# Two low parts one unit sooner between the layers, and one low part moved from GpSimd to VectorE

## The chip, the cores and the metric

The kernel runs on the 8 cores of one Trainium2 chip. Every core runs the same program on its own data: core 2b takes the first half of the positions of image b, core 2b+1 the second half, and nothing is exchanged. The metric is the device time in microseconds (us) of the slowest core.

## What is computed

Two attention layers over images of shape (4, 256, 64, 64); hw = 4096 positions. All 1x1 convolutions are products over the channels.

```python
def layer0(x):                       # q, k, v have 64 channels
    energy = einsum('bcn,bcm->bnm', q, k)
    att = softmax(energy.reshape(b, hw * hw)).reshape(b, hw, hw)   # one softmax over all 4096 x 4096
    out = conv1x1(einsum('bcm,bmn->bcn', v, att), Wo, bo)
    return gamma * out + x
def layer1(x):                       # q, k have 32 channels, v has 256
    energy = einsum('bdi,bdj->bij', q, k)
    attention = softmax(energy, axis=-1)
    return gamma * einsum('bcj,bij->bci', v, attention) + x
```

## The kernel before

TensorE multiplies in a rounded 32-bit format (fp32r). To keep precision, many operands are split into a high part (the rounded value) and a low part (value minus rounded value), and the products of both are added. Making high parts is a copy; making low parts is a subtraction that needs the high part ready.

**First layer.** The positions are cut into 8 chunks of 512 columns (NC = 8) and each chunk into 16 blocks of 128x1024 energies, 128 blocks in all (BLOCKS), numbered i. For a block, TensorE makes the energies (L565), VectorE moves them out of the accumulators and takes their maximum (`evacuate0`, L1189), ScalarE takes the exponential (`exp0`, L909), some engine rounds it to `phi` (L917 on ScalarE, L1103 on GpSimd, L1245 on VectorE), some engine makes the low part `plo` (L1261 on VectorE, L1109 on GpSimd), and TensorE multiplies both by the values (`attend0`, L584). Moving out runs 19 blocks ahead (AHEAD), so the last block is moved out when VectorE's own loop is at i = 108. LAST is 109. Up to there, low parts alternate: even blocks on GpSimd, odd ones on VectorE (`lo_on_pool`). From block 109 on all low parts are VectorE's and the high parts go round ScalarE, GpSimd and VectorE (`hi_on`). `phi` and `plo` have four slots, so a high part of block i also waits until TensorE has finished block i-4.

When the last chunk's maxima are in, TensorE turns them (L575), and VectorE makes the chunk's negated maximum (`negate_max`, L1199). The exponential of block 112, the first of the last chunk, waits for it. In VectorE's order it stands behind the low part of block 109; behind it stand `neg_all` (L1269) and the low part of block 110. Between the blocks at the end TensorE also does output projections (L604). SyncE loads the input again into `xs` for the second layer, place by place, as soon as the last block that used the place has its low part (L472); block 108 used place 1.

**Between the layers** the input of the second layer is projected, chunk by chunk. `project_qk1(n)` on TensorE (L693) makes queries and keys, ScalarE rounds them (L965, L967), and VectorE makes their low parts (`low_qk1`, L1163). `project_values1(n)` (L711) makes the values in four tiles t; ScalarE rounds them (L979), and the low part is made by GpSimd for n in 1, 3, 5, 6 (L1115) and by VectorE for the others (`low_values1`, L1306). Between the tiles TensorE makes 32 "units", energies of 128x512 (`first_unit`, L667); VectorE takes a row maximum of each (`reduce_unit`, L1293). Unit k is number i = k mod 4 of key chunk j = k div 4. Units use two banks of the accumulators in turn, so that unit k waits until VectorE has reduced unit k-2. Unit 4j also waits until the low parts of keys of chunk j are made. The sixth chunk, n = 5 (NC - 3), has units 20 to 25 behind its tiles, one behind each of the first two and two behind each of the others, and `project_qk1(7)` behind the first tile. Units 26 to 31 stand in chunk 6.

VectorE's order between the layers is written out by hand: for every chunk it reduces two units, then makes the low parts of the values n-1 (if they are its own) and of queries and keys n+1, then reduces two more. In chunk 5 that is unit 20, unit 21, `low_values1(4)`, `low_qk1(6)`, unit 22, unit 23, `low_qk1(7)`. After unit 31, `split_rows` (first instruction L1346) makes the row maxima, TensorE turns them (L739), and the first energies of the second layer (L746) follow. The second layer is 4 query chunks of 16 steps.

Of the kernel before, what the change touches and what calls it, by code (L numbers as in the profile page):

```python
# [38 lines left out]
NC = N // BANK  # L39
# [8 lines left out]
BLOCKS = NC * U0  # L48
# [8 lines left out]
AHEAD = RING - 2  # L57
# [30 lines left out]
LAST = BLOCKS - AHEAD  # L88


def v1_bank(n):

    return 2 if n % 2 else 6
# [13 lines left out]
def lo_on_pool(i):  # L107


    return 0 < i < BLOCKS - AHEAD and i % 2 == 0  # L110


def values_on_pool(n):

    return n in (1, 3, 5, 6)
# [85 lines left out]
def build(nc, x, weights, wo0, percol, ident_d, out):  # L201
    ctx = ExitStack()
    with ctx:
# [219 lines left out]
        def lo_done(i):  # L423

            count = len([j for j in range(i + 1) if lo_on_pool(j) == lo_on_pool(i)])
            return (lo_pool if lo_on_pool(i) else lo_dve), count
# [76 lines left out]
        def _(pe):  # L503
# [194 lines left out]
            def project_values1(n):  # L698
# [9 lines left out]
                for t in range(TPC):  # L708
                    for w, xp in parts1:
                        for k in range(CT):  # L710
                            last = mm(ps[:, v1_bank(n) + t // 2, (t % 2) * C:(t % 2 + 1) * C],  # L711
                                      xp[:, n % XBUF, k, t * P:(t + 1) * P],
                                      w[:, WV1 + k * C:WV1 + (k + 1) * C],
                                      start=w is w1_hi and xp is xhi and k == 0,
                                      stop=xp is xlo and k == CT - 1)
                    if t == TPC - 1:
                        last.then_inc(p1_v, 1)
                    done = sum(sum(FIRST_UNITS[m]) for m in range(n)) + sum(FIRST_UNITS[n][:t])
                    for k in range(done, done + FIRST_UNITS[n][t]):
                        j, i = divmod(k, TPC)  # L720
                        if i == 0:

                            pe.wait_ge(p1_lo, j + 1)
                        first_unit(i, j)
                    if n == NC - 3 and t == 0:
                        project_qk1(NC - 1)
                    if n == NC - 1 and t == 0:
                        turn_rows(0, 4)
                    if n == NC - 1 and t == 2:
                        pe.wait_ge(rows_in, 1)  # L730
                        pe.wait_ge(unit_free, UNITS)
                        pe.wait_ge(ones_set, 16)
                        energies1(0, 0)
# [124 lines left out]
        def _(act):  # L858
# [111 lines left out]
            def round_values1(n):  # L970

                act.wait_ge(p1_v, n + 1)
                values = ps[:, v1_bank(n):v1_bank(n) + 2, :].rearrange("p k (t c) -> p (k t) c", c=C)
                if values_on_pool(n):
                    for last in [m for m in range(n) if values_on_pool(m) and m // 2 % 2 == n // 2 % 2]:

                        act.wait_ge(*values_done(last))
                    nc.scalar.copy(v1raw(n), values)
                nc.scalar.copy(v1(n * TPC, TPC)[:, :, 0, :], values).then_inc(p1_vhi, 1)  # L979
# [77 lines left out]
        def _(pool):  # L1057
# [38 lines left out]
            for i in range(BLOCKS):  # L1096
                if hi_on(i) == ON_POOL:
                    pool.wait_ge(s0_exp, i + 1)
                    if i >= SLOTS:

                        pool.wait_ge(s0_av, i - SLOTS + 1)
                    settled(pool)
                    nc.gpsimd.tensor_scalar(phi[:, i % SLOTS, :], ring(i), 1.0, 0.0,  # L1103
                                            ALU.mult, ALU.add).then_inc(hi_pool, 1)
                if lo_on_pool(i):

                    pool.wait_ge(*lo_done(i - 1))
                    pool.wait_ge(*hi_done(i))
                    nc.gpsimd.tensor_tensor(plo[:, i % SLOTS, :], ring(i), phi[:, i % SLOTS, :].bitcast(F32),  # L1109
                                            ALU.subtract).then_inc(lo_pool, 1)  # L1110
# [41 lines left out]
        def _(dve):  # L1152
# [137 lines left out]
            def reduce_unit(k):  # L1290
                dve.wait_ge(unit_energy, k + 1)
                j, i = divmod(k, TPC)
                nc.vector.tensor_reduce(first_neg[:, i, j:j + 1], ps[:, i % 2, :], AX.X, ALU.max,  # L1293
                                        negate=True).then_inc(unit_free, 1)
# [8 lines left out]
            def low_values1(n):  # L1303
                dve.wait_ge(p1_vhi, n + 1)
                values = v1(n * TPC, TPC)
                nc.vector.tensor_tensor(values[:, :, 1, :], ps[:, v1_bank(n):v1_bank(n) + 2, :].rearrange(  # L1306
                    "p k (t c) -> p (k t) c", c=C), values[:, :, 0, :].bitcast(F32), ALU.subtract).then_inc(p1_vlo, 1)
# [10 lines left out]
            def low_qk1(n):  # L1318

                dve.wait_ge(p1_hi, n + 1)  # L1320
                if n < QC:
                    low(qs[D1:2 * D1, cols(n)], ps[0:D1, 4 + n % 2, :], bqk1[0:D1, :], qs[0:D1, cols(n)])
                low(ks[2 * D1:K1, cols(n)], ps[2 * D1:K1, 4 + n % 2, :], bqk1[2 * D1:K1, :],
                    ks[D1:2 * D1, cols(n)]).then_inc(p1_lo, 1)

            low_qk1(0)
            for n in range(NC):
                for i in range(TPC):
                    if i == 2 and n + 1 < NC:
                        if n >= 1 and not values_on_pool(n - 1):  # L1330
                            low_values1(n - 1)
                        if n + 2 < NC:
                            low_qk1(n + 1)
                    reduce_unit(n * TPC + i)
                if n == NC - 3:

                    low_qk1(NC - 1)
# [174 lines left out]
```

## Time and profile before

| | |
|---|---|
| median of 3 runs | 616.75 us (615.26 to 616.76) |
| the profiled execution, its own time | 616.62 us |
| its span on the slowest core (5) | 614.8 us |
| spans of the eight cores | 610.6 to 614.8 us |
| busy on core 5: TensorE, VectorE, ScalarE, GpSimd | 578.5, 496.7, 490.1, 279.3 us |

The span is the time from the first to the last instruction of a core; the profiled execution's own time is 1.8 us more than its slowest span. "Busy" counts compute instructions only. The granted TensorE clock is a share of full speed: 1.00 is 2.4 GHz and 0.50 is 1.2 GHz, and a value in between is a mean over a stretch with both.

### The profile page before, as it was taken

What the parts mean: (1) busy time and instruction counts of PE and PEld (TensorE: products, weight loads), DVE (VectorE), ACT (ScalarE), POOL (GpSimd) and SP (SyncE); (2) the same over time, 40 slices, a digit from 0 to 9 for tenths busy, and PEclk for the clock granted to TensorE, in tenths of its full rate; (3) what the DMA queues carried; (4) which work ended last, traced back from release to release, by engine and by line L of the source; (5) the groups of instructions that cost most, each with busy time, mean ns of one, the idle gap of its engine ahead of it and who ended that gap; (6) DMA issues with size and microseconds to landing.
All of it is one profiled execution on the core that took longest, in us unless ns stands there. A gap on an engine that the chain in (4) does not pass through costs nothing.

```text
span 614.8 us, 7122 instructions; the slowest of 8 cores (610.6 to 614.8 us)
## 1 busy us (share of the span) xinstructions
PE 578.5 (94%) x2510; PEld 452.6 (74%) x2510; DVE 496.7 (81%) x626; ACT 490.1 (80%) x666; POOL 279.3 (45%) x126
## 2 busy tenths in 40 slices
PE   4998999999999999997999989999999999998996
PEld 3776777777777777774667877778788878886885
DVE  3898999999999999999888759886766778765334
ACT  4986999999999999999969435556788868884662
POOL 0862466656566665654349515966466500000000
PEclk9999999999999999999999979999999999998999
DMA  8200000000000000008000000000000002002000
GB/s 244 84 2 1 0 1 0 3 0 1 0 2 0 1 0 1 1 0 254 22 2 1 1 1 0 2 0 1 1 18 0 2 0 52 35 18 51 1 1 35
DMA packets 5494, 12.89 MB, mean 21 GB/s; under 512 B 1362, under 2 KB 1618, under 8 KB 5458
## 3 DMA queue, kind: packets, MB, share of 16 engines
q1 hardware_dynamic: 5458, 12.43, 7.1%
q8 instruction: 20, 0.33, 0.2%
q14 instruction: 16, 0.13, 0.1%
HBM read 10.29 MB, written 2.11 MB: 20 GB/s over the span
## 4 chain that ended last, share of the span: by engine, by line
PE 51%; ACT 30%; issue 9%; DVE 7%; POOL 2%; DMA 1%; SPq 0%; DVEq 0%; POOLq 0%
PE ps L759 28%; ACT phi L917 14%; ACT xs L909 6%; ACT ring_values L909 5%; PE ps L746 5%; PE ps L658 4%; PE ps L515 3%; ACT prob L909 3%; PE ps L711 3%; PE ps L565 2%; PE ps L584 2%; PE ps L604 2%; DMA xs<-x_in 1%; PE ps L667 1%; PE ps L693 1%
## 5 line engine op out<-in xcount | busy, mean ns | idle before, releaser
L1382 DVE TENSOR_TENSOR plo<-prob,phi 128x1024 fp32r<-128x1024 f32 x64 | 89.9, 1404 | 34.0 <-ACT prob L1038 34.0
L584 PE MATMUL ps<-phi,v_low 128*128 128x512 f32 x256 | 107.0, 418 | 10.9 <-POOL plo L1109 7.7
L1029 ACT ACTIVATE phi<-ps 128x1024 fp32r<-128x1024 f32 x64 | 65.7, 1027 | 63.8 <-PE ps L746 63.5
L565 PE MATMUL ps<-ks,qs 128*128 128x512 f32 x256 | 102.4, 400 | 0.9 <-DVE v_low L1163 0.8
L584 PE MATMUL ps<-plo,v_low 128*128 128x512 f32 x256 | 100.9, 394 | 0.0
L565 PE MATMUL ps<-v_low,qs 128*128 128x512 f32 x256 | 100.6, 393 | 0.0
L1149 POOL TENSOR_TENSOR att<-att,prob 128x1024 f32<-128x1024 f32 x30 | 74.0, 2467 | 39.8 <-DVE plo L1382 39.5
L1299 DVE TENSOR_REDUCE unit_neg<-ps 128x1 f32<-128x1024 f32 x48 | 58.7, 1223 | 37.8 <-PE ps L658 37.5
L584 PEld LDWEIGHTS ps<-phi,v_low 128*128 128x128 f32 x256 | 48.0, 188 | 36.3 <-POOL plo L1109 18.5
L759 PE MATMUL ps<-phi,v_low 128*128 128x512 f32 x256 | 70.2, 400 | 4.1 <-DVE att L1444 1.9
L1109 POOL TENSOR_TENSOR plo<-xs,phi 128x1024 fp32r<-128x1024 f32 x21 | 50.6, 2412 | 43.4 <-DVE plo L1261 27.5
L759 PE MATMUL ps<-phi,v_high 128*128 128x512 f32 x256 | 69.7, 396 | 0.0
L1038 ACT ACTIVATE prob<-ps 128x1024 f32<-128x1024 f32 x64 | 65.3, 1020 | 0.0
L1189 DVE TENSOR_SCALAR_CACHE_REDUCE ring_values<-ps 128x1024 f32<-128x1024 f32 x50 | 60.4, 1219 | 4.2 <-PE ps L565 3.4
L1109 POOL TENSOR_TENSOR plo<-ring_values,phi 128x1024 fp32r<-128x1024 f32 x20 | 48.3, 2415 | 31.5 <-DVE plo L1261 18.9
L759 PEld LDWEIGHTS ps<-phi,v_low 128*128 128x128 f32 x256 | 48.5, 191 | 16.6 <-ACT phi L1029 4.8
L1189 DVE TENSOR_SCALAR_CACHE_REDUCE xs<-ps 128x1024 f32<-128x1024 f32 x48 | 58.2, 1219 | 3.1 <-PE ps L565 2.4
L909 ACT ACTIVATE ring_values<-ring_values,neg_max 128x1024 f32<-128x1024 f32 x50 | 58.0, 1161 | 1.4 <-DVE neg_max L1199 1.4
L565 PEld LDWEIGHTS ps<-ks,qs 128*128 128x128 f32 x256 | 48.0, 187 | 14.3 <-DVE v_low L1163 1.6
L909 ACT ACTIVATE xs<-xs,neg_max 128x1024 f32<-128x1024 f32 x48 | 55.7, 1161 | 0.6 <-DVE neg_max L1199 0.6
L759 PEld LDWEIGHTS ps<-phi,v_high 128*128 128x128 f32 x256 | 48.0, 188 | 10.9
L565 PEld LDWEIGHTS ps<-v_low,qs 128*128 128x128 f32 x256 | 48.1, 188 | 10.7
(149 smaller groups left out, 1159.3 us busy)
## 6 DMA issues: line engine op xcount, KB each, us to landing
xs<-x_in SPq DMA_DIRECT2D x16, 512.0 KB, 5.3
y_out<-xs SPq DMA_DIRECT2D x8, 256.0 KB, 2.1
att<-z_dram SPq DMA_DIRECT2D x4, 256.0 KB, 4.6
att<-w_parts SPq DMA_DIRECT2D x1, 384.0 KB, 13.6
att<-w_parts SPq DMA_DIRECT2D x1, 256.0 KB, 5.7
wo0s<-w_o SPq DMA_DIRECT2D x1, 128.0 KB, 13.4
ident<-identity SPq DMA_DIRECT2D x1, 64.0 KB, 8.4
z_dram<-rzg SPq DMA_DIRECT2D x4, 2.0 KB, 3.9
```

Of the source, the lines that this page charges most:

```text
L565: last = mm(dst[:, j, :], qs[:, t * P:(t + 1) * P], k0[:, cols(n)], start=k0 is ks, stop=k0 is k0lo)
L584: last = mm(ps[:, n % 2, :], v0[:, 2 * u + j, :], part[:, i % SLOTS, j * BANK:(j + 1) * BANK], start=u == 0 and j == 0 and part is phi, st ...
L759: return mm(ps[:, 4 + k, :], v1(2 * u + j)[:, 0, lo, k * P:(k + 1) * P], part[:, u % SLOTS, j * BANK:(j + 1) * BANK], start=u == 0 and j = ...
L909: nc.scalar.activation(ring(i), ring(i), ACT.Exp, bias=neg_max[:, n:n + 1], accum_out=sums[:, i:i + 1]).then_inc(s0_exp, 1)
L917: nc.scalar.copy(phi[:, i % SLOTS, :], ring(i)).then_inc(hi_act, 1)
L1029: nc.scalar.activation(phi[:, u % SLOTS, :].rearrange("p (k n) -> p k n", k=2), banks, ACT.Exp).then_inc(s1_hi, 1)
L1038: nc.scalar.activation(prob[:, u % SLOTS, :].rearrange("p (k n) -> p k n", k=2), banks, ACT.Exp).then_inc(s1_prob, 1)
L1109: nc.gpsimd.tensor_tensor(plo[:, i % SLOTS, :], ring(i), phi[:, i % SLOTS, :].bitcast(F32), ALU.subtract).then_inc(lo_pool, 1)
L1149: nc.gpsimd.tensor_tensor(zacc(n), zacc(n), prob[:, u % SLOTS, :], ALU.add).then_inc(s1_sum, 1)
L1189: nc.vector.tensor_scalar(ring(i).rearrange("p (j n) -> p j n", j=2), energy_banks(i), 1.0, None, ALU.mult, ALU.max, accum_out=rmax[:, i:i ...
L1299: nc.vector.tensor_reduce(unit_neg[:, g // GROUP % 2, i, w:w + 1], ps[:, bank:bank + 2, :].rearrange("p k n -> p (k n)"), AX.X, ALU.max, n ...
L1382: nc.vector.tensor_tensor(plo[:, u % SLOTS, :], prob[:, u % SLOTS, :], phi[:, u % SLOTS, :].bitcast(F32), ALU.subtract).then_inc(s1_lo, 1)
```

## The change

Two edits. In chunk 5 (NC - 3) between the layers, VectorE makes `low_values1(4)` and `low_qk1(6)` after one reduced unit instead of two, so that unit 21 is reduced behind them. And `lo_on_pool` ends two blocks sooner, so that block 108, the only even one in the stretch, has its low part made by VectorE (L1261) and not by GpSimd (L1109). VectorE does it at i = 108, behind the moving out of block 127 and ahead of the low part of block 109. GpSimd goes from block 106's low part to block 110's high part.

```diff
+LOWS_AT = {NC - 3: 1}
 def lo_on_pool(i):
-    return 0 < i < BLOCKS - AHEAD and i % 2 == 0
+    return 0 < i < LAST - 2 and i % 2 == 0
...
             low_qk1(0)
             for n in range(NC):
                 for i in range(TPC):
-                    if i == 2 and n + 1 < NC:
+                    if i == LOWS_AT.get(n, 2) and n + 1 < NC:
                         if n >= 1 and not values_on_pool(n - 1):
                             low_values1(n - 1)
                         if n + 2 < NC:
```

## Rows read from the trace of the kernel before

**Rows 1.** Spans and granted clock of two of the cores.
```profile
core 3: 612.2 us, clock 0.995
core 5: 614.8 us, clock 0.990
```

**Rows 2.** Timeline of VectorE, core 5, end of the first layer: start, duration, instruction, [idle before].
```profile
278.30 1.49 DVE L1261 TENSOR_TENSOR plo<-xs,phi 128x1024 fp32r<-128x1024 f32 x1 [0.78 <-ACT phi L917]
279.71 0.28 DVE L1199 TENSOR_REDUCE neg_max<-ps 128x1 f32<-128x128 f32 x1
...
280.73 1.23 DVE L1261 TENSOR_TENSOR plo<-xs,phi 128x1024 fp32r<-128x1024 f32 x1 [0.54 <-POOL phi L1103]
...
283.74 2.06 DVE L1261 TENSOR_TENSOR plo<-xs,phi 128x1024 fp32r<-128x1024 f32 x1
...
287.57 1.94 DVE L1261 TENSOR_TENSOR plo<-xs,phi 128x1024 fp32r<-128x1024 f32 x1
```

**Rows 3.** Timeline of GpSimd, core 5, same stretch.
```profile
276.33 2.38 POOL L1109 TENSOR_TENSOR plo<-xs,phi 128x1024 fp32r<-128x1024 f32 x1 [1.27 <-ACT phi L917]
278.67 2.02 POOL L1103 TENSOR_SCALAR phi<-xs 128x1024 fp32r<-128x1024 f32 x1
...
287.23 1.21 POOL L1103 TENSOR_SCALAR phi<-prob 128x1024 fp32r<-128x1024 f32 x1 [2.51 <-PE ps L584]
```

**Rows 4.** Timeline of ScalarE, core 5: exponential of block 112.
```profile
280.03 1.15 ACT L909 ACTIVATE xs<-xs,neg_max 128x1024 f32<-128x1024 f32 x1 [0.62 <-DVE neg_max L1199]
```

**Rows 5.** Timeline of TensorE, core 5: block 114, the last wait of that stretch.
```profile
289.56 0.50 PE L584 MATMUL ps<-phi,v_low 128*128 128x512 f32 x1 [1.38 <-DVE plo L1261]
```

**Rows 6.** Stretches of core 5: busy time (instructions) by engine, granted clock, DMA.
```profile
290.00:313.50 23.50, 23.41 (x82) 14.84 (x80) 19.66 (x23) 18.52 (x29) 4.71 (x3) 1.00 0.12 41
...
357.00:366.00 9.00, 8.37 (x40) 7.37 (x41) 5.20 (x11) 1.93 (x2) 0.53 (x1) 0.63 0.01 2
```

**Rows 7.** Timeline of VectorE, core 5, chunk 5 between the layers.
```profile
348.84 0.69 DVE L1293 TENSOR_REDUCE first_neg<-ps 128x1 f32<-128x512 f32 x1 [1.43 <-PE ps L667]
351.17 0.69 DVE L1293 TENSOR_REDUCE first_neg<-ps 128x1 f32<-128x512 f32 x1 [1.64 <-PE ps L667]
351.89 1.22 DVE L1306 TENSOR_TENSOR v_high<-ps,v_high 128x1024 fp32r<-128x1024 f32 x1
353.14 0.75 DVE L1163 SCALAR_TENSOR_TENSOR ks<-ps,bqk,ks 32x512 fp32r<-32x512 f32 x1
353.92 1.29 DVE L1293 TENSOR_REDUCE first_neg<-ps 128x1 f32<-128x512 f32 x2
```

**Rows 8.** Timeline of TensorE, core 5: a tile of chunk 5's values begins, units 22 and 23, 24 and 25, 26 and 27.
```profile
350.96 0.40 PE L711 MATMUL ps<-w_hi,phi 128*128 128x256 f32 x2
...
351.68 0.73 PE L667 MATMUL ps<-ks,qs 96*128 96x512 f32 x2
...
354.76 1.01 PE L667 MATMUL ps<-ks,qs 96*128 96x512 f32 x2 [1.64 <-DVE first_neg L1293]
...
356.77 1.39 PE L667 MATMUL ps<-ks,qs 96*128 96x512 f32 x2 [0.29 <-DVE first_neg L1293]
```

**Rows 9.** Timeline of ScalarE, core 5: values 4 and keys 6 rounded.
```profile
346.28 1.02 ACT L979 CAST v_high<-ps 128x1024 fp32r<-128x1024 f32 x1 [1.45 <-PE ps L711]
347.89 0.69 ACT L967 ACTIVATE ks<-ps,bqk 64x512 fp32r<-64x512 f32 x1 [0.60 <-PE ps L693]
```

**Rows 10.** Timeline of VectorE: row maxima on core 5; values' low part and row maxima on core 3.
```profile
364.47 0.19 DVE L1346 TENSOR_REDUCE row_neg<-first_neg 128x4 f32<-128x32 f32 x1
...
352.16 1.23 DVE L1306 TENSOR_TENSOR v_high<-ps,v_high 128x1024 fp32r<-128x1024 f32 x1
...
363.42 0.19 DVE L1346 TENSOR_REDUCE row_neg<-first_neg 128x4 f32<-128x32 f32 x1
```

**Rows 11.** The stretch 555 to 560 us on core 3, then on core 5.
```profile
555.00:560.00 5.00, 4.05 (x18) 3.32 (x19) 4.24 (x5) 1.59 (x3) 0.00 (x0) 1.00 0.07 6
...
555.00:560.00 5.00, 3.13 (x10) 2.41 (x10) 4.90 (x10) 1.94 (x2) 0.00 (x0) 0.81 0.02 0
```

## The prediction

> **What bounds the kernel now.** I first read the spans of the cores [rows 1]: core 5 sets the time with 614.8 us. Its profiled execution took 616.62 us, 1.8 us more than the span, and it stands within 0.13 us of the median 616.75, so the sum below is made against the span and 1.8 is added.
>
> Then the chain that ended last, in order of time. It runs through two places that the diff touches. In the first, 276 to 290 us, the last blocks of the first layer lack low parts: GpSimd makes the low part of block 108, then rounds block 110, then VectorE makes its low part [rows 2, 3], and so on to the wait of TensorE on block 114 that ends at 289.56 [rows 5]. From 290 to 313.5 TensorE is busy 23.41 of 23.5 us [rows 6]. So a microsecond won or lost ahead of 289.56 is won or lost whole. In the second place, 351 to 364 us, VectorE's hand-written order is the chain: it reduces unit 21 at 351.17, makes two low parts to 353.89, and only then reduces unit 22 [rows 7]. Unit 24 waits for that, and TensorE stands still for 1.64 us [rows 8]. Right behind it the granted clock falls: 0.63 on average from 357 to 366 us [rows 6], a mean of the two levels 1.00 and 0.50. The second layer then is bound by TensorE, so what is won here too stays won.
>
> **Edit in chunk 5, its price.** Nothing is added or removed; two low parts (1.22 + 0.75 us) change places with one reduction (0.69 us) [rows 7]. What they read is ready: the values were rounded at 346.28 + 1.02 = 347.30, the keys at 347.89 + 0.69 = 348.58 [rows 9]. The walk on core 5, at full clock:
>
> VectorE reduces unit 20 at 348.84 to 349.53, makes the values' low part 349.56 to 350.78, the keys' 350.81 to 351.56, then reduces unit 21 at 351.59 to 352.28 (before: 351.17 to 351.86). So unit 23, in the bank of unit 21, goes at 352.43 and not at 352.0: 0.4 us lost, the price of the edit. A tile takes 351.68 - 350.96 = 0.72 us, a unit 0.24, the reduction sees it 0.44 us after its start (unit 21's tile ends at 350.73, the reduction starts at 351.17). Unit 22 is reduced at 352.20 to 352.90, unit 23 at 352.92 to 353.61, `low_qk1(7)` runs to 354.39. The tile behind unit 23 ends at 353.4; unit 24 finds everything there (before: 354.76 [rows 8]) and unit 25 goes at 353.76. Units 24 and 25 are reduced at 354.42 to 355.10 and to 355.71. Unit 26 goes at 355.25 (before 356.77) and unit 27 at 355.86. From there two tiles and four units are left: tile to 356.8, units 28 and 29 at 356.8 and 357.15, tile to 358.1, unit 30, tile to 359.05, unit 31, its reduction 359.5 to 360.2. Row maxima begin at 360.2 and not at 364.47 [rows 10]: **4.2 us sooner on core 5**. Of that some 1.5 us is the stall; the rest is that TensorE no longer works at half clock there.
>
> Is it right that the clock stays up? Before, TensorE's idle time was 1.64 us at once and 0.29 and a little more behind it. In the walk it is 0.35 + 0.1 + 0.5 + 0.3 us, spread over four. At another place, the wait near 556 us, the cores stand still for some 1.9 us; core 3 kept its clock of 1.00 through it and core 5 fell to a mean of 0.81 [rows 11]. The wait of 1.38 us at 289.56 is followed by 1.00 [rows 5, 6]. Each gap of the walk is far shorter than either of these waits, so I take it that the clock stays up.
>
> On core 3 the low clock between the layers was shorter. From the values' low part to the row maxima it took 363.42 - 352.16 = 11.26 us, core 5 took 12.58 [rows 7, 10]. The same walk, shifted by 0.27 us, gives 360.47: 2.95 us sooner.
>
> **Edit of block 108, its price.** GpSimd gives up 2.38 us (276.33 to 278.71 [rows 3]); VectorE takes on one more low part, 1.15 us back to back. The low part itself comes no sooner: VectorE is free at 278.30 - 0.78 = 277.52, so it ends at about 278.7, as before. GpSimd is free to round block 110 at about 277.5 instead of 278.67. But VectorE's order behind it pays. The rows show that the two engines take turns: GpSimd's rounding lasts 2.02 us beside VectorE's low part and 1.21 where it came first, and VectorE's low part then lasts 1.94 instead of 1.2 [rows 2, 3]; at 283.74 GpSimd came in between two low parts back to back, and the second took 2.06 [rows 2]. Each rounding so costs VectorE some 1.0 us. Hence 277.5: low part of 108, GpSimd's rounding of 110, low part of 109 follow one another in some order and end at 277.5 + 1.2 + 1.0 + 1.07 = 280.8 (before 279.79). The last chunk's negated maximum moves from 279.71 to 280.7, and the exponential of block 112 from 280.03 to 281.0 [rows 4]. Behind it `neg_all`, then the low part of block 110 at 281.2 instead of 280.73: **0.45 us later**, though its high part came sooner; its wait of 0.54 us for GpSimd [rows 2] has turned into VectorE's own queue. From there VectorE goes on as before: high part 111, low parts 111 to 113, each 0.45 later (block 112's high part, on ScalarE behind the exponential, is ready at 284.3, and GpSimd's turn ends at 285.2, so it hides). At block 114 it is a race of 0.1 us: GpSimd starts on block 116 at about 287.9, VectorE on the low part of 114 at 288.04. Before, GpSimd came first (287.23 against 287.57); if so again, TensorE gets block 114 at 290.05, **0.5 us later**. If VectorE wins, it is at 289.3, 0.25 sooner. I take +0.5, range -0.3 to +1.1, the whole delay of the maximum. The reload of `xs` for block 108's place is released at about the same time, for a use behind 313 us.
>
> The Trainium skill (Advanced Engine Details and Errata, VectorE Performance Modes) says that VectorE's second SBUF port is shared with GpSimd and that they block each other; without that, the maximum would be 0.1 us later only and the low part of block 110 some 0.3 us sooner, the edit a gain. The rows above agree with the rule.
>
> **The sum.** Core 5: 614.8 - 4.2 + 0.5 = 611.1. Core 3: 612.2 - 2.95 + 0.5 = 609.75. But core 5's 614.8 also holds the fall near 556 us: from row maxima to the end it took 250.3 us, core 3 took 248.8 [rows 1, 10], so that fall costs 1.5 us, and which cores it hits should change when everything is shifted. Core 3 with it: 611.3. Core 5 keeping it: 611.1. Some core likely catches it, and I add 0.2 for one that runs a little behind core 3, so I take 611.5 for the slowest; + 1.8 = **613.3 us**, 0.56% faster. Its own range is 612.0 to 614.6.
>
> For the fall of 556 us the Trainium skill (TensorE: Matmul & The Clock Gate, Terms) prices throttled time by (1 - K/N), half of it here; from core 5's mean clock over 555 to 560 that is 5 x 0.19 = 0.95 us for those 5 us alone, of a fall that goes on behind them; the sum goes by the 1.5 us measured.
>
> **The rivals.**
>
> *The clock falls between the layers anyway.* For it: on one and the same wait near 556 us core 5 fell and core 3 did not [rows 11], and short gaps are still there. Against it: the kept clock behind 289.56 [rows 5, 6]. Then part of the row maxima's gain goes, about what the fall near 556 us costs, 1.5 us (the sum): 613.3 + 1.5 = 614.8. Chance 0.16.
>
> *VectorE wins the race at block 114, or GpSimd's head start is worth its 1.2 us.* The first edit is then -0.3 instead of +0.5: 612.5. Chance 0.13.
>
> *The stall only moves.* Unit 23's or 25's wait grows where unit 24's went, since VectorE has the same work from 348.84 to 357. Against it: VectorE stood idle 1.43 and 1.64 us ahead of units 20 and 21 [rows 7], and the moved low parts fill the second of these. Then only edit one acts, and some of the clock: 616.5. Chance 0.07.
>
> *Slower: the clock falls in the stretch that TensorE fills.* Edit one leaves TensorE some 0.9 us idle ahead of block 109 and 1.6 ahead of block 114 (before 1.38). If the clock falls there and low clock reaches into 290 to 313.5 us, each us of it costs half a us, as nothing is idle to take it up. It ends 3.5 us of gain at 7 us low, is slower by over 0.3% from about 11 us low, and at 14 us gives 613.3 + 7 = 620. For it: the fall near 556 us stood behind such a wait. Against: the falls seen lasted less. Chance 0.05.
>
> **Chances and range.** The forecast keeps 0.59. I call 0.3% (1.85 us) what a measurement of this kernel can tell from no change; faster is below 614.9. The forecast and the second rival are faster nearly whole (0.57 + 0.13), the first rival half (0.08): 0.78. Same: the rest of these and the third, 0.17. Slower 0.05. The range takes in the gain of edit one below and the first rival with a late core above: 611.8 to 615.6, leaving out the last two rivals and a bit.
>
> **What would show it.** Right: no L1109 at 276 us and GpSimd's L1103 at about 277.5; L1199 near 280.7; TensorE's block 114 at about 290.05; units 24 and 25 without a wait of 1.64 us; clock 1.00 from 353 to 366 us; row maxima 3.8 us sooner on a core like 5 and 2.5 on one like 3. It is wrong if the clock there still shows a fall, if a new wait on `first_neg` over 1 us stands ahead of unit 23 or 26, or if block 114 comes more than 1.1 us later.

## The result, and the profile after

The changed kernel took 612.85 us (median of 4 runs, 612.31 to 613.11). Four runs of the kernel before have a median of 616.0 us, so the two medians stand 0.51% apart; the recorded ratio is 0.9929, 95% interval 0.991 to 0.9948, and a repeat (experiment 8) gave 0.9924. The forecast was 613.3 us in a range of 611.8 to 615.6, faster. The size came out nearly right, but one term of the sum had the wrong sign, and what sets the slowest core apart from the others was not what the sum had taken.

To compare cores that do not start alike, times are counted below from one instruction that neither edit can move: the start of the last lane maximum of the first layer (L1194 before, L1198 after), on VectorE, right behind the moving out of block 127. Before, on core 5, it starts here.

```profile
277.34 0.17 DVE L1194 TENSOR_REDUCE lane_max<-rmax 128x1 f32<-128x16 f32 x1
```

The table has three places behind it: the last negated maximum (L1199, L1203); the scale, the factor by which VectorE multiplies the first layer's output on its way into the second layer's input (`gscale`, L1274, L1278); and the row maxima (`row_neg`, L1346, L1350). The stretch between the layers is counted from the low part of chunk 2's values, the second one that VectorE makes, to the row maxima. Core 3 of the changed kernel has these two starts for the scale and the stretch:

```profile
312.34 0.29 DVE L1278 TENSOR_SCALAR gscale<-share,rsum,pc 128x8 f32<-128x8 f32 x1
...
339.88 1.22 DVE L1310 TENSOR_TENSOR v_low<-ps,v_low 128x1024 fp32r<-128x1024 f32 x1
```

Read from each core's trace (median of the eight cores, or the spread where they differ):

| | last negated maximum | scale | row maxima | the stretch between the layers | row maxima to the end of the span |
|---|---|---|---|---|---|
| before | 2.38 | 35.27 | 85.1 to 87.1 | 22.3 to 24.3 | 248.8; 250.3 on two cores |
| changed | 3.20 | 35.17 | 82.7 | 20.0 | 248.9; 250.4 on one core |

The spans of the cores in the changed kernel, from the view of the cores:

```profile
core 2: 611.3 us, clock 0.995
core 3: 608.6 us, clock 1.000
core 5: 609.6 us, clock 0.995
```

**Between the layers** the forecast holds. Timeline of VectorE on core 3 of the changed kernel, chunk 5; it answers to [rows 7] and [rows 10]:

```profile
348.55 0.69 DVE L1297 TENSOR_REDUCE first_neg<-ps 128x1 f32<-128x512 f32 x1 [1.43 <-PE ps L671]
349.27 1.22 DVE L1310 TENSOR_TENSOR v_high<-ps,v_high 128x1024 fp32r<-128x1024 f32 x1
350.53 0.75 DVE L1167 SCALAR_TENSOR_TENSOR ks<-ps,bqk,ks 32x512 fp32r<-32x512 f32 x1
351.31 1.98 DVE L1297 TENSOR_REDUCE first_neg<-ps 128x1 f32<-128x512 f32 x3
353.31 0.75 DVE L1167 SCALAR_TENSOR_TENSOR ks<-ps,bqk,ks 32x512 fp32r<-32x512 f32 x1
354.09 2.57 DVE L1297 TENSOR_REDUCE first_neg<-ps 128x1 f32<-128x512 f32 x4
...
359.89 0.19 DVE L1350 TENSOR_REDUCE row_neg<-first_neg 128x4 f32<-128x32 f32 x1
```

Both low parts now stand in what was VectorE's idle time ahead of unit 21, and units 21 to 23 are reduced back to back. TensorE's waits on the same core (answering to [rows 8]) are small and spread, as the walk had them; the lines are unit 23, units 24 and 25, and units 26 and 27:

```profile
352.05 0.50 PE L671 MATMUL ps<-ks,qs 96*128 96x512 f32 x1 [0.26 <-DVE first_neg L1297]
...
353.11 0.73 PE L671 MATMUL ps<-ks,qs 96*128 96x512 f32 x2
...
354.84 1.09 PE L671 MATMUL ps<-ks,qs 96*128 96x512 f32 x2 [0.29 <-DVE first_neg L1297]
```

The two stretches of [rows 6], core 3 of the changed kernel; the column behind the five engines is the granted clock:

```profile
353.00:357.00 4.00, 3.62 (x21) 2.69 (x20) 3.69 (x7) 1.93 (x2) 1.69 (x1) 1.00 0.00 0
357.00:366.00 9.00, 7.94 (x53) 6.69 (x52) 4.87 (x10) 4.79 (x5) 0.70 (x1) 1.00 0.01 2
```

1.00 on all eight cores. The stretch between the layers takes 20.0 us on every core: 3.0 us less than core 3 had before, 4.3 less than core 5 (the forecast: 2.95 and 4.2), and 2.3 less than core 0, which had lost the least clock there.

**At the end of the first layer** it does not. VectorE, core 3 of the changed kernel, answering to [rows 2]:

```profile
277.18 0.17 DVE L1198 TENSOR_REDUCE lane_max<-rmax 128x1 f32<-128x16 f32 x1
277.27 3.19 DVE L1265 TENSOR_TENSOR plo<-xs,phi 128x1024 fp32r<-128x1024 f32 x2
280.38 0.28 DVE L1203 TENSOR_REDUCE neg_max<-ps 128x1 f32<-128x128 f32 x1
280.69 0.16 DVE L1273 TENSOR_REDUCE neg_all<-neg_max 128x1 f32<-128x8 f32 x1
280.77 1.22 DVE L1265 TENSOR_TENSOR plo<-xs,phi 128x1024 fp32r<-128x1024 f32 x1
...
287.61 1.23 DVE L1265 TENSOR_TENSOR plo<-xs,phi 128x1024 fp32r<-128x1024 f32 x1
...
299.56 2.50 DVE L1265 TENSOR_TENSOR plo<-ring_values,phi 128x1024 fp32r<-128x1024 f32 x2 [0.78 <-ACT phi L921]
```

GpSimd, same core, answering to [rows 3]:

```profile
277.39 2.00 POOL L1107 TENSOR_SCALAR phi<-xs 128x1024 fp32r<-128x1024 f32 x1 [2.49 <-PE ps L588]
...
287.63 2.11 POOL L1107 TENSOR_SCALAR phi<-prob 128x1024 fp32r<-128x1024 f32 x1 [2.87 <-ACT prob L913]
```

ScalarE and TensorE, same core, answering to [rows 4] and [rows 5]:

```profile
280.69 1.15 ACT L913 ACTIVATE xs<-xs,neg_max 128x1024 f32<-128x1024 f32 x1 [1.45 <-DVE neg_max L1203]
```
```profile
288.89 0.50 PE L588 MATMUL ps<-phi,v_low 128*128 128x512 f32 x1 [0.66 <-DVE plo L1265]
300.98 0.50 PE L588 MATMUL ps<-phi,v_low 128*128 128x512 f32 x1 [0.15 <-DVE plo L1265]
```

The two low parts and GpSimd's rounding do take turns, 3.19 us for what alone would be 2.4, and the maximum is 0.83 us later. But at block 114 VectorE starts at 287.61 and GpSimd at 287.63. The starts are too near each other to prove an order; the durations do, since VectorE's low part lasts 1.23 us and GpSimd's rounding 2.11, the other way round than before. TensorE has block 114 at 288.89 - 277.18 = 11.71 us, not 12.22 as before.

Most of this is given back in block 121 (300.98). TensorE is still 0.49 us ahead of before within block 120, 0.17 at the start of block 121 and 0.07 in its second half. VectorE waited 0.78 us there for ScalarE's rounding, and that rounding starts 0.86 us later behind the lane maximum than before, which is the lateness of the maximum handed on through ScalarE's unbroken work. ScalarE on core 3, before and changed:

```profile
298.13 1.04 ACT L917 CAST phi<-ring_values 128x1024 fp32r<-128x1024 f32 x1
```
```profile
298.50 1.03 ACT L921 CAST phi<-ring_values 128x1024 fp32r<-128x1024 f32 x1
```

Counted from the lane maxima (277.67 and 277.18) these are 20.46 and 21.32 us. What is left at the scale is 0.10 us won.

### The profile page after: what moved, and what is told of

The parts are those of the page before. It is cut to its first block, busy times and chain, and to the rows that moved or that the text cites. A ratio compares the mean times of both kernels' runs of the same rounds, so it can differ in the third digit from the quotient of the medians.

```text
span 611.3 us, 7121 instructions; the slowest of 8 cores (608.4 to 611.3 us)
## 1 busy us (share of the span) xinstructions
PE 575.9 (94%) x2510; PEld 450.5 (74%) x2510; DVE 497.7 (81%) x627; ACT 490.0 (80%) x666; POOL 276.2 (45%) x125
## 3 DMA queue, kind: packets, MB, share of 16 engines
HBM read 10.29 MB, written 2.11 MB: 20 GB/s over the span
## 4 chain that ended last, share of the span: by engine, by line
PE 51%; ACT 22%; DVE 13%; issue 9%; POOL 2%; DMA 1%; SPq 0%; DVEq 0%
PE ps L763 28%; ACT phi L921 10%; ACT ring_values L913 5%; PE ps L750 5%; ACT xs L913 4%; PE ps L662 4%; PE ps L569 4%; PE ps L519 3%; DVE ring_values L1193 3%; PE ps L588 3%; PE ps L715 2%; ACT prob L913 2%; DVE plo L1265 2%; DMA xs<-x_in 1%; DVE xs L1193 1%
## 5 line engine op out<-in xcount | busy, mean ns | idle before, releaser
L1113 POOL TENSOR_TENSOR plo<-xs,phi 128x1024 fp32r<-128x1024 f32 x20 | 48.2, 2409 | 43.4 <-DVE plo L1265 30.3
L588 PEld LDWEIGHTS ps<-plo,v_low 128*128 128x128 f32 x256 | 48.5, 189 | 10.6 <-issue 1.7
```

The costliest lines, as they stand in the source:

```text
L588: last = mm(ps[:, n % 2, :], v0[:, 2 * u + j, :], part[:, i % SLOTS, j * BANK:(j + 1) * BANK], start=u == 0 and j == 0 and part is phi, st ...
```

## The experiments

All are eight-core runs, with ratios against the kernel before. Where two are set side by side to less than 0.5 us, the stages inside the traces are used: the scale agrees between the cores of one execution to some 0.05 us in most of them. The end of the span behind the row maxima spreads more, by some 0.4 us.

**1. Chunk 5's edit alone.**

```diff
-    return 0 < i < LAST - 2 and i % 2 == 0
+    return 0 < i < BLOCKS - AHEAD and i % 2 == 0
```

> The edit in chunk 5 alone; block 108's low part stays on GpSimd. Theory A (read from the changed kernel's trace): the edit in chunk 5 is the whole gain; from the last chunk's lane maxima to the row maxima 82.8 us on every core (85.8 or more before), from the second values' low part to the row maxima 20.0 us, clock 1.00 between the layers, time as the changed kernel within 0.2 us, some 612.9. Theory B (the prediction's step): without the block's edit there is another 0.5 us to win, 82.3 us and some 612.4.

Ratio 0.9927 (0.9912 to 0.9942), median 613.04 us. Scale at 35.27, row maxima at 82.8, stretch 20.0 us on all cores, clock 1.00 between the layers. So this edit is all of the gain but the 0.1 us seen at the scale, and there was no further 0.5 us to win by leaving the block's edit out.

**2. The block's edit alone.**

```diff
-LOWS_AT = {NC - 3: 1}
+LOWS_AT = {}
```

> Block 108's low part alone on VectorE; chunk 5 as before. Theory A: from the lane maxima to the scale of the second layer's input 35.16 us instead of 35.26, so 0.1 us sooner, and the low clock between the layers is back; time within 0.3 us of the kernel before. Theory B: 35.8 us, 0.5 us slower than before. In both the negated maximum of the last chunk comes 3.2 us behind the lane maxima (before 2.37).

Ratio 0.9991 (0.9978 to 1.0004). Maximum at 3.21, scale at 35.17 (before 35.27), and the stretch between the layers back at 22.2 to 24.2 us. The edit is worth 0.1 us, not minus 0.5; the run time can't tell it from nothing.

**3. TensorE's wait ahead of unit 24 filled, in the kernel before.**

```diff
+FILL = 6
...
+                    if n == NC - 3 and t == TPC - 1:
+                        pe.wait_ge(p1_vlo, 3)
+                        for _ in range(FILL):
+                            mm(ps[:, v1_bank(n + 1), :], xhi[:, n % XBUF, 0, 0:P], w1_hi[:, WV1:WV1 + BANK],
+                               start=True, stop=True)
```

> The kernel before, with six products of 128x512 (0.23 us each) whose results nothing uses, into banks that are free, in TensorE's wait ahead of unit 24; they leave VectorE's order and its stall as they are. They take some 1.4 of the wait of 1.64 us. Theory A: the granted clock falls between the layers because TensorE stood idle, and that fall is the greater part of the chunk 5 edit's gain; filled, the clock stays at 1.00 from 353 to 366 us and the stretch from the second values' low part to the row maxima, 23.0 us (24.0 to 24.3 on the cores that fell longer), becomes 21.5 us on every core; the stall itself is then the other 1.5 us of the 3.0. Rival: the clock falls for another reason, or the stall alone is the gain; then 23.0 us stay, with the clock at about 0.6 behind the wait.

Ratio 0.9973 (0.996 to 0.9987). Nothing in VectorE's order changed, and the stretch is 21.64 us on all eight cores, not 22.3 to 24.3. TensorE on core 2, the six products and unit 24 behind them, and the two stretches:

```profile
352.93 1.66 PE L723 MATMUL ps<-w_hi,phi 128*128 128x512 f32 x6
354.52 1.01 PE L668 MATMUL ps<-ks,qs 96*128 96x512 f32 x2
```
```profile
353.00:357.00 4.00, 3.67 (x15) 2.30 (x15) 3.90 (x6) 1.85 (x2) 2.07 (x1) 1.00 0.00 0
357.00:366.00 9.00, 7.84 (x56) 6.94 (x56) 5.15 (x11) 3.38 (x4) 0.29 (x1) 1.00 0.01 2
```

Work that nobody uses made the kernel faster: the low clock behind the wait goes when the wait is filled. VectorE still stands idle 1.63 us ahead of unit 21 here, so its stall is untouched. The low clock had cost 23.0 - 21.64 = 1.35 us on a core like 3, 24.3 - 21.64 = 2.65 on core 5 and 22.3 - 21.64 = 0.7 on core 0. The rest of the edit's gain, 21.64 - 20.0 = 1.64 us, is the order itself. The clock is thus the greater part of the gain on cores 5 and 7 only.

**4. The race at block 114, turned round.** The changed kernel with 0.15 us of unused work on VectorE ahead of block 114's high part. The first form wrote it into a new tile of 4 bytes per partition:

```diff
+        rz_spare = sb("rz_spare", [P, 1], F32)
...
+                if i == 114:
+                    nc.vector.tensor_reduce(rz_spare[:], neg_max[:], AX.X, ALU.min)
```

> The changed kernel, with one 0.15 us reduction, whose result nothing uses, in VectorE's order ahead of block 114's high part. It makes VectorE late for the race in which it was 0.02 us ahead of GpSimd's rounding of block 116. Theory A: who comes first there decides the edit of block 108: GpSimd first, VectorE's low part of 114 lasts 1.9 instead of 1.2 us, TensorE gets block 114 at about 12.6 us behind the lane maxima (11.7 in the changed kernel, 12.2 before), and the scale of the second layer's input comes at 35.7 to 36.0 us, as the prediction had it, 0.5 to 0.8 us slower than the changed kernel. Rival: the later wait on ScalarE for block 121 takes the difference up, and the scale stays within 0.2 us of 35.16.

Ratio 0.9948 (0.9932 to 0.9964), 613.91 us. The scale comes at 35.66 us on six cores and stays at 35.15 and 35.17 on cores 2 and 4. On these two TensorE had lost clock behind the wait ahead of block 109 (0.79 and 0.75 on average from 278 to 284 us), and so was later with block 112, whose slot GpSimd needs: GpSimd starts only 10.78 and 10.89 us behind the lane maxima, VectorE at 10.48 and 10.50 is first, and its low part lasts 1.23 us. They carry the same added work, and the cores of other runs that lost this clock without it have the same 35.15 to 35.17 us, so it is the order that costs the 0.5 us and not the work.

From the row maxima to the end it took 251.1 us on the typical core instead of 248.9, which the added work can't explain. So the same with an existing tile (the result goes into `rz[:, 0:1]`):

> As the run with the added reduction ahead of block 114's high part, but its result goes into a tile that already exists, so that no address changes. Theory A: GpSimd comes first at block 114 on every core or most, the scale of the second layer's input is at 35.66 us instead of 35.16 behind the lane maxima, the row maxima at 83.2 instead of 82.7; from the row maxima to the end 248.8 us, or 250.3 on cores whose clock falls near 553 us; so some 0.5 us slower than the changed kernel. Rival: the added instruction itself cost the stage behind, and 251.2 us from the row maxima to the end are there again on most cores.

Ratio 0.9921 (0.9905 to 0.9938), 612.84 us; the run time can't tell it from the changed kernel. The stages can: scale at 35.65 on all eight cores, row maxima at 83.2, both 0.5 us later than in the changed kernel. Core 3, VectorE, then GpSimd, then TensorE (which was held 0.66 us there in the changed kernel):

```profile
287.71 2.09 DVE L1267 TENSOR_TENSOR plo<-xs,phi 128x1024 fp32r<-128x1024 f32 x1
```
```profile
287.68 1.05 POOL L1107 TENSOR_SCALAR phi<-prob 128x1024 fp32r<-128x1024 f32 x1 [2.88 <-ACT prob L913]
```
```profile
289.85 0.50 PE L588 MATMUL ps<-phi,v_low 128*128 128x512 f32 x1 [1.59 <-DVE plo L1267]
```

GpSimd is now 0.03 us ahead, lasts 1.05 instead of 2.11 us, and VectorE's low part 2.09 instead of 1.23. This is the course that the prediction had taken for the likelier one, block 114 at 12.6 us and TensorE 1.59 us idle. It ends 0.4 us behind the kernel before at the scale (35.65 against 35.27), where the prediction had 0.5.

And the spare tile alone, with no instruction added:

> The changed kernel with an unused tile of 4 bytes per partition laid ahead of the value tiles, so that these and all later ones move by 4 bytes or what they are aligned to; no instruction is added. Theory: the addresses made the earlier run's second layer longer: the scale stays at 35.16 us, but from the row maxima to the end it takes 249.6 us without and 251.2 us with a late fall of the clock, and more cores than two fall. Rival: addresses do nothing; 248.8 us, or 250.3 on one or two cores, as in the changed kernel.

Ratio 0.9926 (0.9908 to 0.9943), 613.27 us. Scale at 35.16 as it should be, but from the row maxima to the end 249.4 us on the two cores without a late fall of the clock and 250.9 to 251.2 on the six with one: some 0.6 us more than the changed kernel has. So the tile costs that, and the added reduction does not. The run time (612.5 for the changed kernel, 613.27 here) leaves it within the intervals. Why the tile costs time stays open.

**5. Can the late maximum be had early?** The last negated maximum right behind block 108's low part:

```diff
-                if i % 2 and last < BLOCKS and last % U0 == U0 - 1:
+                if i % 2 and last < BLOCKS - 1 and last % U0 == U0 - 1:
                     negate_max(last // U0)
+                if i == LAST - 1:
+                    negate_max(NC - 1)
```

> The changed kernel, with the last chunk's negated maximum made right behind the low part of block 108, ahead of that of 109. Theory A: the edit of block 108 is worth only 0.1 us because the maximum, 0.84 us later, holds up ScalarE, whose rounding of block 121 then holds up TensorE; with the maximum about 1.3 us behind the lane maxima ScalarE has no gap ahead of block 112's exponential, TensorE gets block 114 at 11.0 to 11.5 us and the scale comes at 34.6 to 34.9 us instead of 35.16; time 0.2 to 0.5 us under the changed kernel. Rival: the two engines' turns at the shared reads set that stretch, whatever ScalarE does; then 35.1 to 35.2 us and no gain.

Ratio 0.9917 (0.9901 to 0.9932), 612.38 us. The maximum comes at 1.22 us and ScalarE no longer waits for it, yet the scale is only at 35.00 us instead of 34.6 to 34.9, and TensorE has block 114 at 290.07 - 278.10 = 11.97 us, not 11.0 to 11.5. With the exponentials early, GpSimd's start on block 116 is set by TensorE again, at 287.74, ahead of VectorE's at 288.08 on core 3:

```profile
288.08 1.94 DVE L1265 TENSOR_TENSOR plo<-xs,phi 128x1024 fp32r<-128x1024 f32 x1
```

Part of the early maximum is lost to the same race, which GpSimd now wins by 0.34 us.

**6. Chunk 5's low parts ahead of unit 20.**

```diff
-LOWS_AT = {NC - 3: 1}
+LOWS_AT = {NC - 3: 0}
```

> The changed kernel, with chunk 5's two low parts ahead of unit 20 already, where VectorE stands idle 1.43 us. Theory A: what they read is ready at about 347.3 and 348.6 us of the kernel before's time, so both are done about 0.6 us behind where unit 20's reduction began; unit 21 is reduced in time and unit 23 no longer waits (0.26 us in the changed kernel). The stretch from the second values' low part to the row maxima is 19.6 to 19.8 us instead of 20.0, the time 0.2 to 0.4 us under the changed kernel. Rival: the later reductions of units 22 to 25, behind the last low part of keys, set the pace; then 20.0 us and no gain.

Ratio 0.9921 (0.9904 to 0.9937). The stretch is 19.85 us on every core: 0.15 us less, where 0.2 to 0.4 was expected. Unit 23 no longer waits, but units 26 and 27 still wait 0.29 us for their reductions, which stand behind the last low part of keys as before.

**7. The early maximum and the early low parts together**, with GpSimd's rounding of block 116 made to wait until VectorE has the low part of 114, so that VectorE is always first there (the lines of this wait):

```diff
+                    if i == 116:
+                        pool.wait_ge(*lo_done(114))
```

> The changed kernel with the last maximum made first, the low parts of chunk 5 ahead of unit 20, and GpSimd's rounding of block 116 made to wait until VectorE has made the low part of 114. Theory A: with the maximum first ScalarE is ahead, and the only thing that kept that from paying was that GpSimd came first at block 114 (TensorE at 11.97 us behind the lane maxima); now TensorE gets block 114 at 11.2 us and the scale comes at 34.3 to 34.6 us, against 35.0 with the maximum first alone; the row maxima at 81.8 us (82.7 in the changed kernel); time 0.7 to 1.0 us under the changed kernel. Rival: holding GpSimd back makes block 116 late, which costs as much; then the scale stays at 35.0 us.

Ratio 0.9912 (0.9893 to 0.9931), median 611.54 us. Scale at 34.74 to 34.77 us on seven cores, row maxima at 82.13, 0.6 us sooner than in the changed kernel (the expectation had 0.9). VectorE's low part of 114 lasts 1.22 us again, and TensorE has block 114 at 288.42 - 277.17 = 11.25 us, as expected. VectorE, then TensorE, on core 0:

```profile
287.14 1.22 DVE L1267 TENSOR_TENSOR plo<-xs,phi 128x1024 fp32r<-128x1024 f32 x1
```
```profile
288.42 0.50 PE L588 MATMUL ps<-phi,v_low 128*128 128x512 f32 x1 [0.66 <-DVE plo L1267]
```

That is 0.72 us ahead of experiment 5, but only 0.26 of it reach the scale; at block 120 TensorE is already only 0.16 us ahead of experiment 5 (22.24 against 22.40 us). So the step that failed in this expectation is that the race was the only thing that kept the early maximum from paying. What takes the rest between blocks 114 and 120 was not worked out. The eighth core, 3, lost clock behind block 109 and has its scale at 34.87.

It is the fastest kernel run here; the stages show 0.6 us over the changed kernel, the intervals of the two ratios overlap.

**8. The changed kernel again**, on the chip of experiments 3, 4 (first form) and 7.

> The changed kernel itself, beside the others. Theory A and B: as it was, some 0.7% under the kernel before, scale at 35.16 us and row maxima at 82.7 us behind the lane maxima on every core; the clock stays at 1.00 between the layers.

Ratio 0.9924 (0.991 to 0.9939), 612.5 us. Scale 35.17, row maxima 82.71, stretch 20.0 us on every core, clock 1.00 between the layers. As expected.

## Why the prediction came out as it did

**Chunk 5's edit: right, in mechanism and size.** The walk gave row maxima 4.2 us sooner on core 5 and 2.95 on core 3; the stretch shrank by 4.3 and 3.0. Of the small waits that it named, two are there: 0.26 us ahead of unit 23 (forecast 0.35) and 0.29 ahead of 26 (forecast 0.5); unit 24 waits for nothing, as forecast. That the clock would stay up was argued from other waits in the trace; experiment 3 shows that the wait was what lowered it. The prediction put the stall at "some 1.5 us" and the clock at "the rest"; measured, the order is 1.64 us and the clock 0.7 to 2.65, by core. The rival "the stall only moves" is refuted by experiment 1, which has 20.0 us on every core.

**Block 108's edit: wrong, by sign.** The failed step is the term "+0.5" in the sum, and in it the step "at block 114 it is a race of 0.1 us ... if so again, TensorE gets block 114 at 290.05, 0.5 us later". The turns and the late maximum came in kind as forecast, but two small steps ahead of the race were set too large. Counted from the lane maxima, the negated maximum came at 3.20 us where the forecast's own times give 3.36 (280.7 - 277.34). The low part of block 110 started 0.39 us behind it, not 0.5, because the small reductions between them overlap: `neg_all` lasts 0.16 us, but the low part starts 0.08 behind its start. So the low part of block 110 came 0.20 us later than before and not 0.45, and VectorE reached block 114 at 10.43 us (forecast 10.70), GpSimd at 10.45 (forecast 10.56). The order turned round, and TensorE had its block 0.5 us sooner than before instead of 0.5 later.

A second step failed with it: that what is won or lost ahead of 289.56 "is won or lost whole". What is lost nearly is, as the second form of experiment 4 shows: block 114 is 0.42 us later than before (12.64 against 12.22) and the scale 0.38. What is won is not: of 0.51 us at block 114, 0.10 are left at the scale. The late maximum takes the rest by way of ScalarE's rounding of block 121, for which the prediction had no term.

So the mechanism of the race and its price in the one order were right; what was wrong was to put a single value, and most of the chance, on one side of a margin of 0.1 us that stands at the end of a chain of sums. The rival with VectorE ahead had 0.13; it is what happened, at -0.1 instead of its -0.3.

**The rival "slower", in part.** Its mechanism does occur. In the kernels with block 108's edit, TensorE waits 0.65 and 0.78 us ahead of blocks 108 and 109, and on 8 of the 72 cores profiled with the edit the clock falls behind that (0.72 to 0.81 on average from 278 to 284 us); on the 24 cores without the edit it never does. But it is back at 1.00 by 290 us, before the stretch that TensorE fills. In most of them the waits ahead of blocks 112 and 114 take it up, and the scale comes at 35.15 to 35.17 us, as on the other cores; in experiment 7 it costs 0.12 us. Here is core 7 of experiment 8, where the scale is at 35.17:

```profile
278.00:284.00 6.00, 4.43 (x13) 2.64 (x13) 5.89 (x10) 4.54 (x9) 2.02 (x1) 0.81 0.81 209
```

**What the slowest core adds: right by luck.** The sum gave the slowest core 1.5 us for a fall of the clock near 556 us, as two cores had it before, and 0.2 for running a little behind core 3. In the changed kernel's profiled execution one core, 5, had that fall, and it was not the slowest: core 2 was, with 611.3 us, 2.7 more than core 3. It reached the lane maxima 279.77 us into its span, the others at 276.5 to 277.8. Ahead of a wait of 0.65 us that every core has, and that ends at 65.56 us on core 2 and at 63.2 to 64.5 on the others, it was already 1.7 us behind core 3. There its clock fell, which cost another 0.9 us:

```profile
60.00:65.00 5.00, 4.90 (x30) 4.01 (x28) 5.00 (x9) 4.54 (x8) 0.00 (x0) 1.00 0.01 3
65.00:70.00 5.00, 4.44 (x13) 3.55 (x14) 3.44 (x5) 5.00 (x9) 2.38 (x1) 0.66 0.00 0
```

So the slowest core stood 2.7 us above a core like 3 and not 1.75, and for other reasons. That 613.3 is near 612.85 is owed to errors that cancel: the block's term was 0.6 us too high (+0.5 against -0.1), core 3 began 0.5 us sooner than before (277.18 against 277.67 us at the lane maxima), and what sets the slowest core apart was put 0.95 us too low.

The rule of the Trainium skill that was weighed there (Advanced Engine Details and Errata, VectorE Performance Modes: the second SBUF port is shared with GpSimd, and GpSimd's instructions and 2p (two-port) VectorE instructions block each other; GPSIMD Details counts VectorE instructions with two SBUF inputs in, and a low part is one) agrees with all these runs: GpSimd's rounding lasts 1.05 to some 2.1 us and VectorE's low part 1.2 to some 2.1, by who is first and by how much. Here it was decided by starts 0.02 to 0.04 us apart.

## What to carry to other kernels

Look at the granted clock behind TensorE's waits: here, behind a wait of 1.64 us, it cost 0.7 to 2.65 us on top of the 1.64 us of the order, and putting two small operations into VectorE's idle time removed both. When two engines that share reads arrive within a tenth of a microsecond of each other, price both orders and keep both in the forecast, and if one order is better, say so with a wait instead of leaving it to the race. Judge edits of half a microsecond by stages between two instructions of the trace, not by the slowest core's time.

## What was not expected of the hardware

**The late fall of the clock comes and goes.** All cores of all twelve executions profiled here have the same wait of 1.83 to 1.88 us near 551 to 557 us, and behind it the clock fell on one to seven of the eight. Two cores of the execution behind [rows 11] had it, one in each of the two of the changed kernel, four with chunk 5's edit alone, five in the second form of experiment 4, six with the spare tile and seven in the first form of experiment 4. It cost 1.2 to 1.9 us each time. Second form of experiment 4, the same 6 us on core 0 and on core 3; their waits ended at 552.92 and 552.91 us after 1.87 and 1.86 us:

```profile
553.00:559.00 6.00, 6.00 (x26) 4.90 (x27) 3.78 (x5) 1.97 (x3) 0.00 (x0) 1.00 0.35 24
```
```profile
553.00:559.00 6.00, 6.00 (x20) 4.74 (x21) 3.20 (x4) 1.03 (x3) 0.00 (x0) 0.72 0.11 11
```

TensorE is busy throughout in both, with 26 products begun on one core and 20 on the other. What decides which cores it will be was not found in the traces.

**An unused tile of four bytes moved a stage by 0.6 us.** A tile of 4 bytes per partition, laid ahead of the value tiles, made the way from the row maxima to the end 0.6 us longer in both executions that were profiled with it. On the three cores that kept their clock there it took 249.4 to 249.6 us, in the ten executions without the tile 248.6 to 249.3.
